# Fetching the end rows of the first two chunks ahead of the last stores of an edge pass, in a graph network kernel

**Profiler page.** The page is one execution under the profiler, slowest core; times in us unless marked ns, Lnnn a source line. Parts: engine busy times, 40 slices in busy tenths (PEclk is TensorE's granted clock), DMA queues, the critical chain, the costliest instruction groups (busy, mean ns, idle before and its releaser), DMA issues.

```text
span 9137.2 us, 195812 instructions
## 1 busy us (share of the span) xinstructions
PE 6600.4 (72%) x44452; PEld 5449.7 (60%) x44453; DVE 5385.8 (59%) x9972; ACT 5841.4 (64%) x16689; POOL 6643.9 (73%) x6982
## 2 busy tenths in 40 slices
PE   7877787786677778777667777777777555555554
PEld 6666666665566666666556666666644555555554
DVE  6777777775588677778456555555555333333334
ACT  5666666664466666666446666666656777777776
POOL 5777777776777777777677777777764777777775
PEclk9999999998899999999889999999999777777776
DMA  6555556654455555565445555556555111111112
GB/s 178 164 161 161 161 164 157 157 165 122 131 161 160 160 159 162 157 156 163 137 138 159 160 162 166 165 158 157 164 178 215 54 54 54 54 54 54 54 54 66
DMA packets 887997, 1246.13 MB, mean 136 GB/s; under 512 B 185947, under 2 KB 597943, under 8 KB 886924
## 3 DMA queue, kind: packets, MB, share of 16 engines
q1 hardware_dynamic: 646836, 781.64, 27.3%
q0 software_dynamic: 223200, 457.95, 21.1%
q10 hardware_dynamic: 17552, 1.87, 0.2%
HBM read 819.39 MB, written 422.34 MB: 136 GB/s over the span
## 4 chain that ended last, share of the span: by engine, by line
POOL 39%; issue 24%; DMA 21%; ACT 4%; ACTq 4%; POOLq 4%; PE 3%; DVE 1%; SPq 0%; DVEq 0%
POOL ring L950 28%; DMA ring<-tab_b,idx_all 13%; POOL ring L1009 8%; DMA ring<-z_tab,idx_rel 8%; ACT agg L1498 3%; ACTq L1483 2%; POOLq L943 2%; POOL work L920 2%; POOLq L1004 1%; ACTq L1498 1%; PE ps L1342 1%; PE ps L1343 1%; PE ps L1077 0%; ACT agg L1430 0%; PE ps L1203 0%
## 5 line engine op out<-in xcount | busy, mean ns | idle before, releaser
L950 POOL DMA_INDIRECT ring<-tab_b,idx_all x4983 | 4751.2, 953 | 1596.5 <-issue 1155.5
L1077 PE MATMUL ps<-tab_a 128*128 128x128 f32 x20544 | 3018.5, 280 | 5.4 <-issue 5.4
L1077 PEld LDWEIGHTS ps<-tab_a 128*128 128x128 f32 x20544 | 2815.9, 198 | 5.9 <-issue 5.9
L1498 ACT ACTIVATE agg<-ring 128x128 f32 x5136 | 1165.7, 297 | 2274.8 <-POOLq L934 2176.0
L1075 PE MATMUL ps<-ident,agg 128*128 128x128 f32 x5136 | 1460.0, 284 | 1410.7 <-ACT agg L1498 1302.4
L1893 DVE TENSOR_TENSOR_SCAN agg<-agg,ps 128x512 f32<-128x512 bf16 x1284 | 1638.7, 1276 | 979.9 <-PE ps L1084 978.9
L1009 POOL DMA_INDIRECT ring<-z_tab,idx_rel x1661 | 1567.3, 944 | 561.1 <-issue 419.7
L1371 PE MATMUL ps<-ring,tab_a 128*128 x6848 | 1224.8, 353 | 862.6 <-POOLq L1014 495.8
L1487 ACT ACTIVATE tab_a<-tab_a 128x256 f32 x5136 | 1702.3, 404 | 41.2 <-issue 31.7
L1075 PEld LDWEIGHTS ps<-ident,agg 128*128 128x128 f32 x5136 | 743.1, 145 | 1642.6 <-issue 1470.8
L1371 PEld LDWEIGHTS ps<-ring,tab_a 128*128 128x128 f32 x6848 | 1129.6, 258 | 958.4 <-issue 958.4
(11 more groups left out here) (320 smaller groups left out, 3187.3 us busy)
## 6 DMA issues: line engine op xcount, KB each, us to landing
agg<-row_two SPq DMA_DIRECT2D x1284, 256.0 KB
scan_rows<-agg SPq DMA_DIRECT2D x1284, 256.0 KB
ring<-tab_b,idx_all POOLq DMA_INDIRECT x4983
z_tab<-tab_a SPq DMA_DIRECT2D x84, 512.0 KB, 3.5
ring<-z_tab,idx_rel POOLq DMA_INDIRECT x1661
tab_b<-work SPq DMA_DIRECT2D x42, 448.0 KB, 3.1
work<-in_x SPq DMA_DIRECT2D x26, 448.0 KB, 5.4
z_tab<-work SPq DMA_DIRECT2D x14, 512.0 KB, 3.7
```

The costliest lines, as they stand in the source:

```text
L950: g.indirect_dma_start(ring[:, to:to + P], None, tab_b, bass.IndirectOffsetOnAxis(ap=idx_all[:, c:c + 1], axis=0)).then_inc(s_rows[G % HG] ...
L1077: last = mm(to, tabs[at.s][:, t, h * P:(h + 1) * P], hot_t[at.s][:, h, t * P:(t + 1) * P], start=False, stop=(h == 1))
L1498: last = a_(rows[s][:, t, :], ring[:, bass.ds(slot[t], P)], ACT.Copy)
```

**Timings so far.**

| what | value |
|---|---|
| time, median of 3 runs | 9166.03 us (9158.58 to 9171.35) |
| profiled execution, its own time | 9140.09 us |
| its span in the profile | 9137.2 us |
| mean granted clock of TensorE | 0.918 |
| POOL busy | 6643.9 us (73%) |
| PE busy | 6600.4 us (72%) |
| ACT busy | 5841.4 us (64%) |
| DVE busy | 5385.8 us (59%) |
| edge gathers (L950) | 4751.2 us busy in 4983, 953 ns each |
| share of L950 in the chain that ended last | 28% |
| share of end row gathers (L920) in that chain | 2% |

**Reference program.**

```python
def _edge_conv(x, src, dst, W1, b1, W2, b2, n_nodes):
    xi = x[dst]
    xj = x[src]
    m = jnp.concatenate([xi, xj - xi], axis=-1)
    h = jax.nn.relu(m @ W1 + b1) @ W2 + b2
    agg = jax.ops.segment_max(h, dst, num_segments=n_nodes)
    return jnp.where(jnp.isfinite(agg), agg, 0.0)
...
x = relu(_edge_conv(x, src, dst, W1_in, b1_in, W2_in, b2_in, n))
x = relu(_edge_conv(x, src, dst, W1_hid, b1_hid, W2_hid, b2_hid, n))
x = _edge_conv(x, src, dst, W1_out, b1_out, W2_out, b2_out, n)
...
x = _layernorm(x + _L0_gnn_ref(...))
x = _layernorm(x + _L1_gnn_ref(x, weights, src, rel, dst))
```

**Change tried.** The control rows get one more row, done_row. It holds, for each pair of blocks, 16 times the number of stores on each of the two semaphores s_st that cover the pair's tiles, (tiles + 7) >> 3. Behind the last edge gather of the passes of layers two and three, POOL now reads two entries of it, waits for the stores of chunk 0's blocks, issues the seven gathers of chunk 0, and the same for chunk 1. Then it waits for all the stores of the pass, as before, and goes on with chunk 2. Behind layer one all is as it was. The wait for the sentinel row (s_sent) stands ahead of the early gathers. The control rows of the relation pass keep their number (NCTL2).

```diff
+        done_row = control[96:97, NJ * P:(NJ + 1) * P]
...
-                    sp.dma_start(free_row, flat_rows(3 * NQ, NCTL)).then_inc(s_ctl, 16)
+                    sp.dma_start(control[96:97, 0:(NJ + 1) * P], flat_rows(3 * NQ, NCTL)).then_inc(s_ctl, 16)
...
+            def early_ends(l):
+
+                for c in range(2):
+                    stored = pool.value_load(done_row[:, ((c + 1) * CB - 1) // 2:((c + 1) * CB + 1) // 2],
+                                             min_val=0, max_val=16 * (NG // 2))
+                    for s in range(2):
+                        pool.wait_ge(s_st[s], stored + 16 * (NG // 2) * (l - 1))
+                    tick()
+                    gather_ends(l, c, c)
+
             def gather_ends(l, c, s):
-                if l < 3:
+                if l < 3 or c < 2:
                     pool.wait_ge(s_xt, l * NC + c + 1)
                 else:
                     pool.wait_ge(s_res, c + 1)
...
             for l in range(3):
                 if l > 0:
-                    for c in range(NC):
+                    for c in range(0 if l == 1 else 2, NC):
                         gather_ends(l, c, c % 2)
...
+                pool.wait_ge(s_sent, 16 * (l + 1))
                 if l == 1:
                     pool.wait_ge(s_keys, 16)
+                    early_ends(2)
                 if l == 2:
                     for s in range(2):
                         pool.wait_ge(s_crs[s], 16 * (NQ // 2))
+                    early_ends(3)
                 for s in range(2):
                     pool.wait_ge(s_st[s], 16 * (NG // 2) * (l + 1))
-                pool.wait_ge(s_sent, 16 * (l + 1))
                 if l == 0:
                     pool.wait_ge(s_er, 6)
-            for c in range(NC):
+            for c in range(2, NC):
                 gather_ends(3, c, c % 2)
...
-                assert pv(v.tensor_copy(ctl_f[:, 3 * NQ:NCTL], free_i)) == PV_BLK
+                pv(v.tensor_copy(ctl_f[:, 3 * NQ:3 * NQ + NJ], free_i))
+                pv(v.memset(ctl_f[:, 3 * NQ + NJ:NCTL], 0.0))
+                pv(v.tensor_scalar(done_i[0:NS, :], upto, 2.0 * GT - 1.0, None, ALU.add))
+                pv(v.tensor_scalar(done_i[0:NS, :], done_i[0:NS, :], 3, None, ALU.arith_shift_right))
+                assert pv(v.tensor_scalar(ctl_f[0:NS, 3 * NQ + NJ:NCTL], done_i[0:NS, :], 16.0, None, ALU.mult)) == PV_BLK
```

More of the change, by code:

```diff
@@ L66, in gnn_kernel @@
     NQ = -(-NT // P)
-    NCTL = 3 * NQ + NJ
+    NCTL = 3 * NQ + NJ + 1
     NTP = NQ * P
@@ L86, in gnn_kernel @@
     RUNS = SC // P
+    NCTL2 = 3 * NQ + NJ
     RP = -(-NCH // RUNS)
@@ L102, in gnn_kernel @@
     z_tab = nc.dram_tensor("z_tab", (NB * P * R, P), F32).ap()
-    ctl_rows2 = nc.dram_tensor("ctl_rows2", (NCTL, P), I32).ap()
+    ctl_rows2 = nc.dram_tensor("ctl_rows2", (NCTL2, P), I32).ap()
     b2_rows = nc.dram_tensor("b2_rows", (3, P), F32).ap()
@@ L204, in gnn_kernel @@
         free_f = a.cut(NJ)
+        done_i = a.cut(1, I32)
         b2neg = a.cut(3 * P, F32, 1)
@@ L337, in gnn_kernel @@
         free2_i = a.cut(NJ, I32)
-        ctl2_f = a.cut(NCTL)
-        ctl2_t = a.cut(P, I32, NCTL)
+        ctl2_f = a.cut(NCTL2)
+        ctl2_t = a.cut(P, I32, NCTL2)
         assert a.at <= RUNS * NST
@@ L499, in gnn_kernel @@
         PV_FROM = PV_PAST + 2
-        PV_BLK = PV_PAST + 13
+        PV_BLK = PV_PAST + 17
         PV_CTL = PV_BLK + 1
@@ L849, in _ @@
                 sp.dma_start(to, rel_rows(n * NQ, (n + 1) * NQ)).then_inc(s_ctl2, 16)
-            sp.dma_start(free_row, rel_rows(3 * NQ, NCTL)).then_inc(s_ctl2, 16)
+            sp.dma_start(free_row, rel_rows(3 * NQ, NCTL2)).then_inc(s_ctl2, 16)
             for j in range(CB):
@@ L1168, in rank_products @@
                     pe.wait_ge(s_rk, RK_BLK)
-                    last = tr(ps[0:NCTL, 6, P:2 * P], ctl2_f, ident[:, :])
+                    last = tr(ps[0:NCTL2, 6, P:2 * P], ctl2_f, ident[:, :])
                 else:
@@ L2215, in rank_work @@
                     rk(v.tensor_scalar(need2_i, at2_i, 9, None, ALU.arith_shift_right))
-                    rk(v.tensor_copy(ctl2_f[:, 3 * NQ:NCTL], free2_i))
+                    rk(v.tensor_copy(ctl2_f[:, 3 * NQ:NCTL2], free2_i))
                     rk_wait()
@@ L2222, in rank_work @@
                     dve.wait_ge(s_rp, 7)
-                    rk(v.tensor_copy(ctl2_t, ps[0:NCTL, 6, P:2 * P]))
+                    rk(v.tensor_copy(ctl2_t, ps[0:NCTL2, 6, P:2 * P]))
                     assert ranked[0] == RK_CTL
```

**Forecast.** POOL's end-row gathers were taken to bound the stretch behind layer two, TensorE the relation tables behind layer three. Savings of 17.8 + 12 - 0.5 = 29 us from 9166 gave 9137 us, expected between 9124 and 9150.

**Outcome.** New time over old: 0.9973, so close to no change.

| what | before | with the change |
|---|---|---|
| median of 12 runs each | 9176.3 us (9158.58 to 9182.19) | 9148.92 us (9140.39 to 9155.45) |
| ratio, 95% interval | | 0.9973 (0.9966 to 0.998) |
| profiled execution, its own time | 9140.09 us | 9142.38 us |

The kernel is faster by 0.27%, some 25 us by the ratio (0.0027 x 9176), against 29 us forecast. The pair of profiles does not show this: the profiled execution of before took 9140 us, 18 us less than the quickest of its 12 timed runs. So single stretches are compared here, each measured from an event beside it, and not the two spans. The time from a pass's last edge gather until its last store has landed is called the drain here.

A forecast was written before the change was run, and what follows sets the result against it.

The forecast's parts named there:

- all of POOL's time: Behind layer two, POOL is the bound up to the last chunk, so 14 early gathers of 1.27 us save 17.8 us.
- leave the drain as it is: In layers two and three's edge passes, the change only uses POOL's idle time, 21.3 us behind layer two; the drain stays unchanged.
- The slower end of the forecast: Early gathers delay the drain's last stores, boundaries give back their gains, clock slightly lower: about 9175 us; over 0.2% slower: 0.03.
- only the start: Behind layer three, TensorE bounds the relation tables, so only their earlier start counts: 12.6 us at best, some 12 with queue wait.
- the load of x: Behind layer three, VectorE's fourth step needs x, released by VectorE's end and landing 5.4 us after issue, limiting the earlier start.
- The added work: Three short VectorE operations in the setup and two POOL register loads: under 1 us together, 0.5 us in the sum.

**Why the direction was right, and which three steps of the prediction failed.**

The kernel became faster by 0.27% because POOL, idle while the last stores of an edge pass drained, now gathers the end rows of the first two chunks in that time. The main cause is shown by taking it away: with the change's new control row made and loaded, but no gather issued early, the ratio was 1.0003; with the whole change it was 0.9973 and, on another chip, 0.9971. Behind layer two the stretch from the last edge gather to the last end row gather fell from 145.6 us (mean of three profiles without early gathers there) to 129.8 us (mean of four with all 14). Behind layer three the stretch from the last edge gather to the first product of the relation tables fell from 52.7 to 41.9 us (three profiles each). That is 15.8 and 10.8 us, 26.6 together. A third stretch, behind layer one, grew by 3.1 to 6.6 us, which leaves 20 to 23.5 us, beside 25 us by the ratio (18 to 31).

*Behind layer two all of POOL's time was said to count, 14 gathers of 1.27 us.* The mechanism held: with 7 gathers early the stretch fell by 9.4 us, with 14 by 14 to 17. A theory of latency, in which only the first chunk matters, would have given the whole with 7. The gain also reached the next pass: from the last edge gather of layer two to the first of layer three it took 161.9 us without the early gathers and 146.4 us with all 14 (means). The size was forecast as 17.8 us and measured as 15.8. The gathers are in fact 1.25 us apart, which makes 17.5, and the early ones did not quite fit: POOL got to the first of them 3.6 to 4.7 us after the last edge gather had ended (not some 2), and in three of the four profiles it stood for 1.7, 2.9 and 3.6 us ahead of chunk 2, where the usual pause is 0.3 us.

*The change was said to leave the drain as it is.* This step failed behind layer two. The last store was handed over 17.6 to 17.8 us after the start of the last edge gather in the three profiles without early gathers there, and 18.2, 18.4, 20.2 and 20.8 us after it in the four with all 14. With gathers in flight ScalarE's last eviction waited for the landing of an earlier store: it stood idle for 1.2 to 2.2 us ahead of it, without them for 0.8 to 0.9. In two of the traces this store took 2.60 and 2.85 us to land; before it had landed within 2.3 us. The Trainium skill, in "DMA: Bandwidth & Descriptors", section "SWDGE vs HWDGE vs iDMA", says that the engines serve the queues of both kinds in turn; the longer landings agree with this. The other part is the clock. In the two drains of over 20 us TensorE had stood idle for 2.0 and 2.4 us (2.1 us before), worked again and then ran for some 3 us at a granted clock of 0.50, the lower of its two levels (1.2 GHz); over the first 8 us the mean was 0.79, in the other drains behind layer two 1.00. Three of the ten drains with early gathers show this and none of the 14 without, but in one of the three the slow products begin at 4474.4 us and the first early gather only at 4474.7. So it stays open whether the early gathers bring it. Behind layer three the eviction lost at most 0.1 us. The slower end of the forecast had been built on this step, with all of the gain given back; the later last store took 0.4 to 3 us of it, behind layer two.

*Behind layer three only the start was said to count, some 12 us.* The mechanism held: the stretch from the first relation product to the relation pass stayed at 195 to 197 us in all profiles, so nearly every microsecond of the earlier start is kept. The size came out as 10.8 us. The step that was off is the load of x, which VectorE's fourth step needs: it was taken to be issued when VectorE ends, with 0.6 us for the queue. But SyncE issues it in program order behind its own last store, and that waits for ScalarE's last eviction, so it went out 1.9 us behind VectorE's last scan and landed 4.8 us later. The same 1.9 us stand in the trace of the kernel before (6763.0 against 6761.1), so this could have been read ahead of the change. With x loaded early the stretch was 38.0 us, 3.5 shorter. And of the 14 early gathers seven do nearly all the work there: with only chunk 0 early the stretch was 42.1 us.

*The added work was put at under 1 us, 0.5 in the sum.* This step failed, although the added operations are that short: four on VectorE (the prediction counted three), 0.6 us together. Behind layer one the stretch from the last edge gather to the first end row gather was 44.2 us before and 47.3 to 50.8 us in all seven profiles with the longer code. Of this, 2.9 to 3.0 us are a pause in VectorE's work amid fourteen like operations. In four of the seven another 3 us came from TensorE: its 56 products for the end rows took 11.2 to 11.3 us at a mean granted clock of 0.51 to 0.52 (its lower level, 1.2 GHz), where they took 9.0 to 9.3 us at 0.71 to 0.74 otherwise, and the 28 ahead of them 5.8 to 6 us instead of 4.6 to 5. TensorE had stood idle for 12.6 to 12.8 us ahead of them in all seven (9.7 us before), so the pause does not decide which kind it is, and the whole change showed both, in one profile each. Packets of the instruction queue fall into the pause, so a late fetch of code is a likely reason for it. The Trainium skill, in "Runtime: NRT & Kernel Launch", section "Instruction fetch mechanics", says an engine streams its code in blocks and that crossing into the next is mostly hidden; here, if it is that, it is not. Since only one profile of before exists and no run moved the code alone, this is argued and not shown. The run with the row alone (4.5 us over before by the medians, by the ratio's interval -5 to +11 us) agrees with it without proving it.

*The sum.* Forecast were 17.8 + 12 - 0.5 = 29 us; the stretches give 15.8 + 10.8 less 3 to 6.6 us. The added work is the term that was furthest off, six to thirteen times its forecast.

*The absolute time.* 9137 us was reckoned from a median of three runs, 9166 us; over 12 runs before took 9176.3 us. So 9148.92 us lies at the edge of the range, while the difference was off by about 4 us (29 forecast, 25 measured).

Not settled: why the profile of the kernel before is quicker than nearly all others in places that the change does not touch. From its first to its last edge gather the pass of layer two took 2104.3 us there and 2108.5 to 2114.0 us in the seven others, the pass of layer three 2128.1 against 2127.0 to 2135.3. That one execution was also 18 us quicker than any of its kernel's 12 timed runs, so it may simply have been a quick one. The runs with the row alone bound a side effect of this kind to 11 us in all.

**What to carry to other kernels.**

Where an engine waits for a whole stage to be stored and then binds the next stage, give it the first pieces of that next stage on waits for just the parts they read; it is worth nearly the full issue time of what fits in the idle time (here 15.8 of 17.5 us), as the drain grows a little by it. Where the next stage is bound by another engine, only the first start counts, so look for what else that start waits for, in the program order of every queue (here the load of x behind the last store); half the early work may then be enough. To read a gain of 0.3% from profiles, measure each stretch from an event beside it, since two executions differed by as much elsewhere.

**What the runs showed of the hardware.**

- Beside a few more instructions in the setup a pause of 2.9 us appeared in a straight piece of VectorE's code far behind them: between the ninth and tenth of fourteen equal operations, in seven of seven profiles with the longer code, and not in the one without. Its cause is not shown.
- The same 56 products took 9.0 to 9.3 us at a mean granted clock of 0.71 to 0.74 and 11.2 to 11.3 us at 0.51 to 0.52, and one kernel showed both in two executions.
- POOL's first gather behind a long wait can come late: 3.34 and 2.42 us after the last store had landed in two executions, 0.72 us in the profile of before.
- With fourteen indirect gathers of 64 KB beside the last stores of a pass, the last store behind layer two was handed over 0.4 to 0.6 us later in two profiles and 2.4 to 3 us later in two in which the granted clock fell too.
